# The turned adjacency mask is made on VectorE from a block-exchanged load instead of by a TensorE transpose

## The edit

The load brings adj in a second time, in four transfers, with its 32x32 blocks exchanged: block (i, j) of the tile adj_t is block (j, i) of adj. VectorE compares adj_t into m_le0 and transposes every 32x32 block of it into m_t; the two together are the full transpose. m_self is made from m_t. The TensorE transpose, its PSUM tile, the ScalarE copy and the two semaphores around them go. The tiles att3 and sc3 change places in the order of allocation. (Two helpers that nothing calls are added as well and left out here.)

```diff
+        adj_t = sb("adj_t", [P, 2, P], I32)
...
+        att3 = sb("att3", [P, H, P])
         sc3 = sb("sc3", [P, H, P])
-        att3 = sb("att3", [P, H, P])
...
-        ps_mask = ps_mix3b = bank("bank2")
+        ps_mix3b = bank("bank2")
...
                     sp.dma_start(adj_i[:, g1.slot, :], g1.row(adj)).then_inc(adj_load_done[g1.slot], 16)
 
+                if g1:
+                    for i in range(4):
+                        sp.dma_start(adj_t[i * R:(i + 1) * R, g1.slot, :].rearrange("r (j c) -> r j c", c=R), g1.row(adj)[:, i * R:(i + 1) * R].rearrange("(j r) c -> r j c", r=R)).then_inc(adjt_load_done[g1.slot], 16)
...
-                if g0:
-                    pe.wait_ge(mask_le0_done, g0.count())
-                    if g0.has_past(1):
-                        pe.wait_ge(mask_self_done, g0.count(back=1))
-                    if g0.has_past(4):
-                        pe.wait_ge(h4b_lo_done, g0.count(back=4))
-                    pe.transpose(ps_mask[:, 0:P], m_le0[:], eye[:]).then_inc(mask_turn_done, 1)
...
-                    if g3.has_next(3):
-                        pe.wait_ge(mask_self_done, g3.count(back=-3))
...
-                if g0:
-                    act.wait_ge(mask_turn_done, g0.count())
-                    act.activation(m_t[:, g0.slot, :], ps_mask[:, 0:P], ACT.Copy)
...
                 if g1:
+                    dve.wait_ge(adj_load_done[g1.slot], g1.slot_count())
                     dve.tensor_scalar(m_nat[:, g1.ring, :], adj_i[:, g1.slot, :], 0, -BIG, ALU.is_equal, ALU.mult).then_inc(mask_nat_done, 1)
...
-                    dve.wait_ge(adj_load_done[g0.slot], g0.slot_count())
-                    dve.tensor_scalar(m_le0[:], adj_i[:, g0.slot, :], 0, -BIG, ALU.is_le, ALU.mult).then_inc(mask_le0_done, 1)
+                    dve.wait_ge(adjt_load_done[g0.slot], 4 * g0.slot_count())
+                    dve.tensor_scalar(m_le0[:], adj_t[:, g0.slot, :], 0, -BIG, ALU.is_le, ALU.mult).then_inc(mask_le0_done, 1)
...
+                if g0:
+                    dve.wait_ge(mask_le0_done, g0.count())
+                    dve.transpose(m_t[:, g0.slot, :], m_le0[:])
+
                 if g1:
                     if g1.has_past(4):
                         dve.wait_ge(max4_done, g1.count(back=4))
-                    dve.tensor_tensor(m_self[:, g1.ring, :], ps_mask[:, 0:P], noteye[:], ALU.mult).then_inc(mask_self_done, 1)
+                    dve.tensor_tensor(m_self[:, g1.ring, :], m_t[:, g1.slot, :], noteye[:], ALU.mult)
```

More of the change, by code:

```diff
@@ L218, in gat_layers_kernel @@
         mask_nat_done = sem("mask_nat_done")
+        adjt_load_done = [sem(f"adjt_load_done{k}") for k in range(2)]
         mask_le0_done = sem("mask_le0_done")
-        mask_turn_done = sem("mask_turn_done")
-        mask_self_done = sem("mask_self_done")
         stats0_done = sem("stats0_done")
@@ L492, in mix, with mix_head, keep_warm @@
                 return pe.matmul(dst[:], att_lo[:], val_hi[:], start=False, stop=True)
+            def mix_head(dst, val_hi, val_lo, att_hi, att_lo):
+                pe.matmul(dst, val_hi, att_hi, start=True, stop=False)
+                pe.matmul(dst, val_hi, att_lo, start=False, stop=False)
+                return pe.matmul(dst, val_lo, att_hi, start=False, stop=True)
+            def keep_warm(dst, n):
+                for _ in range(n):
+                    pe.transpose(dst[:, 0:P], eye[:], eye[:])
             def score_rows():
```

## What the kernel has to compute

```python
# x: (128, 128, 512) f32; adj: (128, 128, 128) int32, holds 0 and 1
def layer0(h, W, a, adj):                       # layers 1 and 2 are alike, with axis=2
    Wh = h @ W
    e = leaky(s_i[:, :, None] + s_j[:, None, :])   # s = Wh @ halves of a
    e = where(adj > 0, e, -9e15)
    attention = softmax(e, axis=1)
    return leaky(attention @ Wh)

mask = (adj > 0) | eye(N)                       # layer 3: two gat_layers, softmax over axis=1
x = x + layer0(relu(layernorm(x)), W0, a0, adj)
x = x + layer1(relu(layernorm(x)), adj, W1, a1)
x = x + layer2(relu(layernorm(x)), adj, Wfc, Wattn)
x = x + layer3(adj, relu(layernorm(x)), ...)    # 4 heads of 256, then 1 head of 512
```

## Baseline

| what | before |
|---|---|
| median of 3 runs | 3225.99 us |
| profiled execution | 3222.88 us, span 3221.1 us |
| PE (TensorE) busy | 3134.9 us, 97% |
| DVE (VectorE) busy | 2647.4 us, 82% |
| ACT (ScalarE) busy | 2526.8 us, 78% |
| POOL (GpSimd) busy | 1659.0 us, 52% |
| window 1600.00 to 1624.50 us | PE 24.50, DVE 20.53, ACT 19.59, POOL 12.92 us busy; granted clock 1.00 |
| chain that ended last | PE 96%, DVE 2%, ACT 1% |
| load of adj, 64 KB, from issue to landing | 2.1 us |
| longest single wait of TensorE | 16.6 us, once, L534 for m_self (L1269) |
| ScalarE copy to m_t (L809) | 271 ns, 128 times |

### Profiler output for the unedited kernel

One profiled execution on the slowest core, in us unless ns is written; L12 is line 12 of the kernel. 1 busy time (PEld: TensorE's weight loads), 2 busy tenths in 40 slices (PEclk: granted clock), 3 DMA queues, 4 the chain that ended last, 5 costly groups with the idle time before them and its releaser, 6 DMA issues.

```text
span 3221.1 us, 55704 instructions
## 1 busy us (share of the span) xinstructions
PE 3134.9 (97%) x17312; PEld 2626.2 (82%) x17312; DVE 2647.4 (82%) x8429; ACT 2526.8 (78%) x6552; POOL 1659.0 (52%) x2967
## 2 busy tenths in 40 slices
PE   2899999999999999999999999999999999999997
PEld 2688888888888888888888888888888888888886
DVE  7688888888888888888888888888888888888885
ACT  3778878887887887887887887788788788788784
POOL 5455555555555555545545555555555555554552
PEclk8899999999999999999999999999999999999998
DMA  3000000000000000000000000000000000000000
GB/s 129 22 27 26 23 27 24 25 27 23 27 27 23 26 27 23 26 27 23 26 23 27 26 23 27 24 26 27 23 26 27 23 26 27 23 26 26 25 19 17
DMA packets 60071, 88.91 MB, mean 28 GB/s; under 512 B 6624, under 2 KB 23136, under 8 KB 59776
## 3 DMA queue, kind: packets, MB, share of 16 engines
q1 hardware_dynamic: 59776, 85.35, 8.4%
HBM read 51.77 MB, written 33.55 MB: 26 GB/s over the span
## 4 chain that ended last, share of the span: by engine, by line
PE 96%; DVE 2%; ACT 1%; POOL 0%; DMA 0%; issue 0%; SPq 0%; DVEq 0%; ACTq 0%
PE ps_bank L476 22%; PE ps_bank L478 22%; PE ps_bank L477 22%; PE ps_bank L601 4%; PE ps_bank L669 4%; PE ps_bank L680 4%; PE ps_bank L612 4%; PE ps_bank L497 2%; PE ps_bank L490 2%; PE ps_bank L491 2%; PE ps_bank L492 2%; PE ps_bank L660 2%; PE ps_bank L618 2%; PE ps_bank L703 1%; DVE sb_h L1144 1%; DVE sb_h L1133 1%
## 5 line engine op out<-in xcount | busy, mean ns | idle before, releaser
L1078 POOL TENSOR_TENSOR sb_val_lo<-sb_h,sb_val_hi 128x512 fp32r<-128x512 f32 x128 | 165.1, 1290 | 669.5 <-DVE sb_s L1378 661.5
L476 PE MATMUL ps_bank<-sb_w_hi,sb_hT_hi 128*128 128x512 f32 x1024 | 422.2, 412 | 0.0
L476 PE MATMUL ps_bank<-sb_w_hi,sb_mix_hi 128*128 128x512 f32 x1024 | 415.7, 406 | 1.9 <-DVE sb_mix_lo L1213 1.6
L478 PE MATMUL ps_bank<-sb_w_hi,sb_hT_lo 128*128 128x512 f32 x1024 | 404.7, 395 | 0.0
L478 PE MATMUL ps_bank<-sb_w_hi,sb_mix_lo 128*128 128x512 f32 x1024 | 404.6, 395 | 0.0
L477 PE MATMUL ps_bank<-sb_w_lo,sb_hT_hi 128*128 128x512 f32 x1024 | 404.0, 395 | 0.0
L477 PE MATMUL ps_bank<-sb_w_lo,sb_mix_hi 128*128 128x512 f32 x1024 | 403.8, 394 | 0.0
L1094 POOL TENSOR_TENSOR sb_h<-sb_x,sb_h 128x512 f32<-128x512 f32 x128 | 163.9, 1281 | 274.7 <-ACT sb_h L853 274.7
L897 ACT ACTIVATE sb_h<-ps_bank 128x512 f32<-128x512 f32 x128 | 76.6, 598 | 247.6 <-PE ps_bank L478 247.6
L476 PE MATMUL ps_bank<-sb_w_hi,sb_h_hi_b 128*128 128x512 f32 x512 | 234.4, 458 | 0.0
L478 PEld LDWEIGHTS ps_bank<-sb_w_hi,sb_mix_lo 128*128 128x128 f32 x1024 | 191.9, 187 | 47.1
(11 more groups left out here) (246 smaller groups left out, 10497.5 us busy)
## 6 DMA issues: line engine op xcount, KB each, us to landing
sb_x<-in_x SPq DMA_DIRECT2D x128, 256.0 KB, 2.7
out<-sb_x SPq DMA_DIRECT2D x128, 256.0 KB, 2.0
sb_adj_i<-in_adj SPq DMA_DIRECT2D x128, 64.0 KB, 2.1
sb_x<-in_w SPq DMA_DIRECT2D x3, 1024.0 KB, 5.7
sb_sc<-in_w SPq DMA_DIRECT2D x3, 256.0 KB, 6.3
sb_att<-in_w SPq DMA_DIRECT2D x3, 256.0 KB, 6.1
sb_val3a<-in_w SPq DMA_DIRECT2D x3, 256.0 KB, 5.9
sb_val3b<-in_w SPq DMA_DIRECT2D x3, 256.0 KB, 6.2
```

The costliest lines, as they stand in the source:

```text
L476: pe.matmul(dst[:], a, wh[:, k, q * F:(q + 1) * F], start=(k == 0), stop=False)
L478: return pe.matmul(dst[:], b, wh[:, k, q * F:(q + 1) * F], start=False, stop=(k == n - 1))
L1078: pool.tensor_tensor(val_lo2[:], h2[:], val_hi2[:].bitcast(F32), ALU.subtract).then_inc(val2_lo_done, 1)
```

## On the chip

The edit hardly moved the run time (-0.44%).

The changed kernel takes 3209.62 us, the median of 6 runs (3209.34 to 3213.18), and the kernel before, beside it, 3225.07 us (3222.77 to 3226.04). The medians differ by 15.5 us, or 0.48%. The ratio on record is 0.9956, with a 95% interval of 0.9945 to 0.9966, which is a gain of 11 to 18 us.

A forecast was written before the change was run, and what follows sets the result against it. TensorE, busy for 97% of the span, was taken to bound the kernel; the removed transpose's 0.12 us over 128 graphs gives about 15 us, the ScalarE copy nothing, VectorE's transpose is absorbed: 3211 us, range 3206 to 3217 us.

The forecast's parts named there:

- 0.12 us from the starts around the transpose: TensorE's stream, each graph: two products and the transpose take 0.59 us, undisturbed products 0.233 us each, so the transpose costs 0.12 us.
- the forecast's 15 to 16 us: Whole kernel: removing the TensorE transpose over 128 graphs gains 16 us at most, about 15 us.
- that 3211 us: Predicted time of the changed kernel, range 3206 to 3217 us; faster by over 0.2% given 0.88.
- no share: ScalarE copy that goes, 0.27 us a graph: not on the path, gives nothing more.
- a wait of 1.20 us for GpSimd: VectorE: its added transpose, taken as 0.2 to 0.3 us, should be absorbed where VectorE idles 1.20 us for GpSimd.
- About 3 us: Four extra loads: landed by about 1622.5, the comparison reading them starts at 1625.39, so nearly 3 us are left.
- The strongest way to the other side: Loads land over 3 us later, VectorE stalls before third layer's bias, about 1 us a turn exposed, roughly 3340 us; slower: 0.06.
- The single wait of 16.6 us for the turned mask: Start-up, TensorE: this wait should only move to the next wait on VectorE.
- hold the weight loads up there by a microsecond or two: Start-up: the four extra loads may delay the weight loads by a microsecond or two.

## Review

### Why the prediction was right

**The main cause.** TensorE ran without gaps in the steady state (2750.00 us busy between 150 and 2900 us), and each turn lost the slot of one instruction. With the TensorE transpose alone put back into the changed kernel, all else left as changed, the time was 3223.83 us against 3224.03 us for the kernel before. In three variants on the same chip that don't have it, it was 3210.84 us (the ScalarE copy put back), 3212.77 us (three more VectorE transposes a turn) and 3211.18 us (the new loads and the VectorE transpose left out). The pitch, the time of one turn, shows it without the noise of the start: 24.29 us in both kernels that have the transpose, 24.18 us in the three variants that don't, and 24.20 us in the profiled execution of the changed kernel, its longest.

**The size of the slot.** The forecast took 0.12 us from the starts around the transpose, 0.59 us for what two undisturbed products do in 0.47 us, and not its listed 0.27 us. That was the step that decided the number: 128 x 0.27 us would have been 35 us. By the pitch the slot is 24.29 - 24.18 = 0.11 us, 14 us over 128 turns. By the medians of one chip it is 13 us (3223.83 us with the transpose put back, 3210.84 and 3211.18 us in the first and the last of the three variants without it). The medians of the two kernels (3209.62 us after, 3225.07 us before) differ by 15.5 us, with an interval of 11 to 18 us. So the forecast's 15 to 16 us was a little too large against the 13 to 14 us that the slot measured, and that 3211 us came within 1.4 us of 3209.62 us is in part luck: the remaining 2 us lie within the spread of the runs.

**The ScalarE copy is worth nothing.** The forecast gave it no share. Put back alone, it left the time at 3210.84 us. It fits into a gap between the starts of its neighbours: they lie 0.46 us apart with the copy between them and 0.44 us apart without it.

**VectorE absorbs its transpose, but not where the forecast said.** The forecast named a wait of 1.20 us for GpSimd further down the turn. That wait is 1.20 us after the change too (158.9 us over all turns, 159.1 us before). VectorE's timeline at the place, before:

```profile
1626.10 0.28 DVE L1264 CUSTOM_DVE_ANT_0 sb_sc<-ps_bank,sb_m_self 128x128 f32<-128x128 f32 x1
1626.30 0.08 DVE L1264 DVE_READ_ACCUMULATOR2_ANT sb_mn<- 128x1 f32 x1
1626.42 0.29 DVE L1269 TENSOR_TENSOR sb_m_self<-ps_bank,sb_noteye 128x128 f32<-128x128 f32 x1
1626.96 0.69 DVE L1273 TENSOR_TENSOR sb_val_lo<-ps_bank,sb_val_hi 128x512 fp32r<-128x512 f32 x1 [0.25 <-ACT sb_val_hi L900]
```

After, the transpose lasts 0.31 us and takes 0.23 us of the stream, but it starts 0.21 us behind the start of the reduction ahead of it (the CUSTOM row), where m_self had started 0.32 us behind it. So m_self moved by 0.12 us only, got shorter itself (0.25 us, 0.29 before), and the wait for ScalarE behind it fell from 0.25 to 0.18 us (from 30.7 to 22.9 us over all turns). Why m_self was later and longer directly behind the reduction is open. Its source is not the reason: with the new loads and the VectorE transpose left out it read SBUF too, and again started 0.32 us behind the reduction and lasted 0.29 us. The 1.20 us are a reserve that wasn't touched: only three more transposes cut it, to 0.88 us, and the pitch still stayed at 24.18 us.

The Trainium skill, VectorE: DVE Perf Modes, "The three transpose paths", gives 311 ns for VectorE's pass (in bf16) and says that it turns only the 32x32 blocks, each by itself. The trace agrees on the duration, with 306 ns for f32; the blocks are exchanged by the load in this kernel. The same page of the Trainium skill, "Rules for kernel authors", prefers TensorE for a 128x128 transpose if PSUM is a fit destination. Here the measurement decides the other way: the pass that lasts longer (0.31 us, 0.27 us on TensorE) is the better one, because it runs on an engine that waits (VectorE 83% busy), and its rival runs on one that has no gaps in the steady state.

**The loads had their margin.** About 3 us were forecast between landing and use, and 3.1 us were there. The strongest way to the other side, a late landing that blocks VectorE in order, did not come about: the comparison that reads the loads shows no idle time ahead of it in any turn, and without the loads and the VectorE transpose the kernel took 3211.18 us, no less than with them.

**The start-up.** The single wait of 16.6 us for the turned mask moved on as forecast; one of 18.5 us stands at TensorE's next wait for VectorE. It ends at 60.08 us, where that wait ended at 59.59 us before, so nothing is gained there. The loads may hold the weight loads up there by a microsecond or two, said the forecast; the four issues do take 1.91 us ahead of one weight load in the first turn and 2.10 us ahead of three in the third, but with the loads and the VectorE transpose left out TensorE's wait ends at 59.88 us, 0.2 us earlier, and the time is no shorter (3211.18 us).

### What to carry to other kernels

Where one engine runs without gaps, price an instruction on it by the starts of its neighbours with and without it, not by its listed duration, and multiply by the turns. A slower way on an engine that waits can beat a faster one on the engine that has no gaps, as it did here; count the idle time of that engine close behind the new place, the gaps between starts that no row lists included, and give the data a landing margin that is read from the timeline. Then put back one part at a time: the parts that look like gains and aren't (here a copy, two semaphores, a PSUM tile) show themselves.

### What the runs showed of the hardware

- A lone TensorE transpose of 128x128 f32 between products costs 0.11 us of the stream, though it is listed with 0.27 us: the next product starts 0.02 to 0.03 us after it but then lasts 0.48 instead of 0.40 us, and the one behind that starts 0.32 us later instead of 0.23 us. The cost is booked on the neighbour. Two other transposes that follow one another in the changed kernel (L577 at 1611.00, L581 at 1611.11) start 0.11 us apart as well.
- VectorE transposes of 128x128 f32 follow one another at about 0.2 us (three took 0.58 us to the next start), against 0.306 us listed for one alone.
- Four loads of 16 KB in runs of 128 bytes each take 1.8 us from issue to landing, against 2.0 us for the plain load of 64 KB. With 0.47 us of SyncE's issue for each of the four, 1.89 us a turn, the whole 64 KB lands some 3.7 us behind the first issue. At this load it cost the kernel no time.
- The six executions of the changed kernel differ by 3.8 us (3209.34 to 3213.18). In the longest, the only one with a trace, the pitch is 24.20 to 24.21 us in every stretch of 19 turns, against 24.18 us over all 114 turns in the three variants without the TensorE transpose, which is some 2.3 us longer in sum. It was not taken in one series with them, so whether this belongs to the execution or to where it ran is open.
- The granted clock in the start-up differs between profiled executions: from 108 to 120 us it was 1.00 in that of the changed kernel and 0.72 to 0.86 in the five others.
